# Cross-attention and ternary feed-forward on one core: fill products for TensorE in the last steps, hidden rounding on ScalarE there, and a reordered drain

## The edit

Twelve products per step that nobody reads are put on TensorE in steps 60 to 63 (three at each place where g products stood), nine at the start of step 64, and eight at the end of each step from 64 on. The rounding of the hidden row (`h_round`) moves from VectorE to ScalarE (`round_h`) in steps 60 to 65. In the drain steps from 65 on, VectorE does the second normalisation of one batch ahead of the hidden product of the other, and a down-projection's sum of step 64 moves into step 65; GpSimd's two scale steps change places there. The first transposes of the probabilities in step 64 wait for the first 12 heads alone. The last batch's hidden row is rounded, converted, transposed and copied in two halves, in two PSUM banks.

```diff
+        def last_ht(half):
+            return (free_ps[0], v_ps)[half][:, :].bitcast(BF16)[:, 0:HIDDEN // 2]
...
-                hidden_scale()
+                if i <= BATCHES:
+                    hidden_scale()
                 second_scales()
+                if i > BATCHES:
+                    hidden_scale()
...
-                        act.activation(ht[:, :], ht_ps, ACT.Copy)\
-                            .then_inc(ht_copied, 1)
+                        if i - 4 < BATCHES - 1:
+                            act.activation(ht[:, :], ht_ps, ACT.Copy).then_inc(ht_copied, 1)
+                        else:
+                            act.activation(ht[:, 0:256], last_ht(0), ACT.Copy).then_inc(ht_copied, 1)
+                            act.wait_ge(ht_ready, i - 2)
+                            act.activation(ht[:, 256:512], last_ht(1), ACT.Copy).then_inc(ht_copied, 1)
+
+                def round_h():
+                    b, e = i - 3, (j + 1) % 2
+                    if runs(b) and not next_group(i) and runs(i - 2):
+                        act.wait_ge(hscale_done, b + 1)
+                        act.wait_ge(hw_done, b)
+                        act.activation(hr, hh, ACT.Copy, scale=hscale[:, e:e + 1], bias=ROUND).then_inc(h_rounded, 1)
...
-                        act.activation(hw[:, :], hr, ACT.Copy, bias=-ROUND).then_inc(hw_done, 1)
+                        if b < BATCHES - 1:
+                            act.activation(hw[:, :], hr, ACT.Copy, bias=-ROUND).then_inc(hw_done, 1)
+                        else:
+                            act.activation(hw[:, 0:256], hr[:, 0:256], ACT.Copy, bias=-ROUND).then_inc(hw_done, 1)
+                            act.wait_ge(h_rounded, b + 2)
+                            act.activation(hw[:, 256:512], hr[:, 256:512], ACT.Copy, bias=-ROUND).then_inc(hw_done, 1)
...
                 exp_scores(0, 0, 12)
                 copy_ht()
                 copy_v(*fills[1]) if fills else None
+                if scored:
+                    round_h()
                 copy_x2t()
...
                 gate_tanh()
+                if not scored:
+                    round_h()
                 whole_h()
...
                 def h_round():
+                    if not next_group(i) and runs(i - 2):
+                        return
...
-                    dve.tensor_scalar(hr, hh, hscale[:, e:e + 1], ROUND, ALU.mult, ALU.add).then_inc(h_rounded, 1)
+                    if i - 3 < BATCHES - 1:
+                        dve.tensor_scalar(hr, hh, hscale[:, e:e + 1], ROUND, ALU.mult, ALU.add).then_inc(h_rounded, 1)
+                    else:
+                        for m in range(2):
+                            part = slice(m * 256, (m + 1) * 256)
+                            dve.tensor_scalar(hr[:, part], hh[:, part], hscale[:, e:e + 1], ROUND, ALU.mult, ALU.add)\
+                                .then_inc(h_rounded, 1)
...
+                if drain and i > BATCHES and hidden:
+                    h_silu()
+                if drain and i > BATCHES:
+                    late_down()
+                if drain and i > BATCHES and second:
+                    x2_norm()
...
+                if drain and i > BATCHES and second:
+                    x2_round()
+                if drain and i > BATCHES and hidden:
+                    h_times_up()
...
+            def keep_busy(n):
+                for m in range(n):
+                    pe.matmul(G_BANK[1][:, 0:GCOLS], at_hi[:, m, :], ctx_hi[:, 0:GCOLS], start=True, stop=True)
...
                         make_g(G_BANK[n % 2], 1 - p, k * GH + n)
+                    elif runs(i) or n < 3:
+                        if n == 0 and runs(i) and next_group(i - 1):
+                            pe.wait_ge(g_copied, i * GH)
+                        if i <= BATCHES:
+                            keep_busy(3)
...
-                            pe.wait_ge(p_ready, b * 2 + 2)
+                            pe.wait_ge(p_ready, b * 2 + (2 if runs(i) else 1))
                         elif n == 1:
+                            if not runs(i):
+                                pe.wait_ge(p_ready, b * 2 + 2)
...
                 make_up()
+                if not runs(i):
+                    keep_busy(8)
```

More of the change, by code:

```diff
@@ L511, in step @@
                 extra, fills = more_fills(i)
+                scored = runs(i)
                 def copy_pt(n):
@@ L722, in h_times_up @@
                     dve.wait_ge(hdeq_done, i - 2)
+                    if not next_group(i - 1):
+                        dve.wait_ge(h_rounded, i - 3)
                     dve.scalar_tensor_tensor(hh, up_ps[:, :], hdeq[:, e:e + 1], gs, ALU.mult, ALU.mult)\
@@ L827, in add_down, with late_down, down_rows @@
                 def add_down():
-                    b = i - 4
+                    down_rows(i - 4)
+                def late_down():
+                    if i == BATCHES + 1:
+                        down_rows(i - 5)
+                def down_rows(b):
                     if runs(b):
@@ L928, in step @@
                     s_reciprocal(1, 12, HEADS)
-                if second and drain:
+                if i == BATCHES and second:
                     x2_stats()
-                if second and drain:
+                if i == BATCHES and second:
                     x2_mean()
-                if hidden and drain:
+                if i == BATCHES and hidden:
                     h_silu()
-                if hidden and drain:
+                if i == BATCHES and hidden:
                     h_times_up()
-                if second and drain:
+                if i == BATCHES and second:
@@ L948, in step @@
                     h_scale()
-                if second and drain:
+                if i == BATCHES and second:
                     x2_scale()
-                if second and drain:
+                if i == BATCHES and second:
                     x2_round()
-                if hidden and drain:
+                if i == BATCHES and hidden:
                     h_round()
-                if drain:
+                if i == BATCHES:
                     add_y()
-                if drain:
+                if drain and i > BATCHES and second:
+                    x2_stats()
@@ new lines, in step @@
+                if drain and i > BATCHES and second:
+                    x2_mean()
+                if drain and i > BATCHES and hidden:
+                    h_silu()
+                if drain and i > BATCHES:
+                    late_down()
+                if drain and i > BATCHES and second:
+                    x2_norm()
+                if drain and i > BATCHES and second:
+                    x2_max()
+                if drain and i > BATCHES and second:
+                    x2_step()
+                if drain and i > BATCHES and second:
+                    x2_scale()
@@ new lines, in step @@
+                if drain and i > BATCHES and second:
+                    x2_round()
+                if drain and i > BATCHES and hidden:
+                    h_times_up()
+                if drain and i > BATCHES and hidden:
+                    h_max()
+                if drain and i > BATCHES and hidden:
+                    h_step()
+                if drain and i > BATCHES and hidden:
+                    h_scale()
+                if drain and i > BATCHES and hidden:
+                    h_round()
@@ L1055, in transpose_h @@
                     b = i - 4
-                    if runs(b):
+                    if b == BATCHES - 1:
+                        for m in range(4):
+                            if m % 2 == 0:
+                                pe.wait_ge(hw_done, b + 1 + m // 2)
+                            last = pe.transpose(last_ht(m // 2)[:, m % 2 * TOKENS:(m % 2 + 1) * TOKENS],
+                                                hw[:, m * 128:(m + 1) * 128], ident_bf[:, :])
+                            if m % 2 == 1:
+                                last.then_inc(ht_ready, 1)
+                    elif runs(b):
                         pe.wait_ge(hw_done, b + 1)
@@ L1153, in make_down @@
                         for m in range(4):
+                            if m == 2 and i == BATCHES + LAG - 1:
+                                pe.wait_ge(ht_copied, i - 2)
                             last = pe.matmul(down_ps, ht[:, m * 128:(m + 1) * 128],
```

## What the kernel has to compute

```python
def _act_quant(x):
    scale = 127.0 / jnp.clip(jnp.max(jnp.abs(x), axis=-1, keepdims=True), 1e-05)
    xq = jnp.clip(jnp.round(x * scale), -128.0, 127.0) / scale
    return x + jax.lax.stop_gradient(xq - x)
def _bitlinear(x, w):
    return jnp.einsum('bsi,oi->bso', _act_quant(x), _weight_quant(w))
...
# attention: sim = q k^T * 64**-0.5; attn = softmax(sim); out = (attn v) Wo + bo
gate = jax.nn.silu(_bitlinear(x, w_gate))
up = _bitlinear(x, w_up)
return _bitlinear(gate * up, w_down)
...
x = x + attention(layernorm(x), ctx_768)
x = x + feed_forward(layernorm(x))
```

## Where the time went without the edit

| | us |
|---|---|
| median of 3 runs | 678.52 (677.87 to 678.87) |
| profiled execution, its own time | 680.3 |
| span of the profiled execution | 678.6 |
| busy in the span: TensorE matmuls / VectorE / ScalarE / GpSimd | 640.1 / 608.2 / 569.3 / 496.2 |
| mean granted TensorE clock, share of full | 0.983 |
| granted clock 560 to 610 us / 620 to 650 us / 650 to 660 us / 670 to 679 us | 1.00 / 0.91 to 0.93 / 0.67 / 0.50 |

### Its profile

One profiled execution on the slowest core, in us unless ns is written; L12 is line 12 of the kernel. 1 busy time (PEld: TensorE's weight loads), 2 busy tenths in 40 slices (PEclk: granted clock), 3 DMA queues, 4 the chain that ended last, 5 costly groups with the idle time before them and its releaser, 6 DMA issues.

```text
span 678.6 us, 15066 instructions
## 1 busy us (share of the span) xinstructions
PE 640.1 (94%) x4538; PEld 561.7 (83%) x4538; DVE 608.2 (90%) x1637; ACT 569.3 (84%) x1274; POOL 496.2 (73%) x778
## 2 busy tenths in 40 slices
PE   8899999999999999999999999999999999998873
PEld 8788888888888888888888888888888888886662
DVE  6967999999999999999999999999999999999975
ACT  5787998898898889888988988898889888986443
POOL 1577878778887877788788778877877887784430
PEclk9999999999999999999999999999999999999877
DMA  6466536464554656555365645536564553555200
GB/s 220 139 172 171 171 112 190 136 176 139 137 171 115 189 142 177 139 146 172 101 186 151 189 123 164 152 109 182 155 182 135 162 149 106 156 156 150 70 22 16
DMA packets 172303, 98.88 MB, mean 146 GB/s; under 512 B 5824, under 2 KB 165440, under 8 KB 172224
## 3 DMA queue, kind: packets, MB, share of 16 engines
q1 hardware_dynamic: 172224, 97.93, 50.7%
HBM read 53.34 MB, written 44.56 MB: 144 GB/s over the span
## 4 chain that ended last, share of the span: by engine, by line
PE 39%; ACT 19%; DVE 16%; POOL 15%; issue 11%; DVEq 0%; ACTq 0%; POOLq 0%
PE score_ps L1104 12%; POOL prob L429 10%; PE free_ps L1086 7%; POOL g_lo L422 5%; ACT prob L555 4%; ACT g_hi L502 3%; ACT prob_t L518 3%; ACT g_full L526 3%; PE v_ps L1040 2%; PE v_ps L1042 2%; PE v_ps L1041 2%; ACT vst L534 2%; DVE hbuf L723 2%; DVE hmax L728 2%; DVE prob L802 2%
## 5 line engine op out<-in xcount | busy, mean ns | idle before, releaser
L422 POOL TENSOR_TENSOR g_lo<-g_full,g_hi 128x308 fp32r<-128x308 f32 x240 | 196.3, 818 | 111.6 <-ACT g_full L526 111.4
L429 POOL TENSOR_TENSOR prob<-prob,rowrcp 128x924 f32<-128x924 f32 (+1 forms) x128 | 159.0, 1262 | 8.2 <-DVE rowrcp L811 8.2
L1104 PE MATMUL score_ps<-vp,prob_t 128*128 128x128 f32 (+1 forms) x1280 | 158.5, 281 | 4.4 <-DVE prob L802 4.4
L1104 PEld LDWEIGHTS score_ps<-vp,prob_t 128*128 128x128 f32 (+1 forms) x1280 | 152.9, 197 | 5.2 <-DVE prob L802 5.2
L518 ACT ACTIVATE prob_t<-free_ps 128x512 f32<-128x512 f32 (+1 forms) x192 | 95.7, 532 | 35.3 <-PE free_ps L1086 35.3
L806 DVE TENSOR_REDUCE rowsum<-prob 128x12 f32<-128x924 f32 (+1 forms) x128 | 100.7, 786 | 9.7 <-ACT prob L555 9.6
L1086 PE MATMUL free_ps<-ident,prob 128*128 128x128 f32 (+1 forms) x640 | 94.0, 277 | 13.3 <-POOL prob L429 8.3
L555 ACT ACTIVATE prob<-prob,rstd 128x924 f32<-128x924 f32 (+1 forms) x128 | 103.4, 808 | 3.1 <-DVE prob L802 3.1
L795 DVE TENSOR_REDUCE rowmax<-score_ps 128x12 f32<-128x924 f32 (+1 forms) x128 | 101.1, 790 | 1.6 <-PE score_ps L1132 1.6
L802 DVE TENSOR_TENSOR prob<-score_ps,rowmax 128x924 f32<-128x924 f32 (+1 forms) x128 | 101.1, 790 | 0.1
L534 ACT ACTIVATE vst<-v_ps 122x512 f32<-122x512 f32 (+1 forms) x158 | 95.6, 605 | 4.4 <-PE v_ps L1042 4.3
(11 more groups left out here) (119 smaller groups left out, 1530.0 us busy)
## 6 DMA issues: line engine op xcount, KB each, us to landing
vp<-vp_dram SPq DMA_DIRECT2D x64, 576.0 KB, 4.6
vp_dram<-vst SPq DMA_DIRECT2D x64, 308.0 KB
vp_dram<-vst SPq DMA_DIRECT2D x32, 256.0 KB
vp_dram<-vst SPq DMA_DIRECT2D x32, 180.0 KB
xt_in<-xt_dram SPq DMA_DIRECT2D x16, 256.0 KB, 4.8
x_in<-x_dram SPq DMA_DIRECT2D x16, 256.0 KB, 4.9
vp_dram<-vst SPq DMA_DIRECT2D x32, 128.0 KB
out_dram<-out_sb SPq DMA_DIRECT2D x16, 256.0 KB, 4.8
```

Source lines behind the costliest of these rows:

```text
L422: pool.tensor_tensor(lo, g_full[:, n % 2, :].rearrange("p (b k) -> p b k", b=GROUP), hi.bitcast(F32), ALU.subtract).then_inc(g_split, 1)
L429: pool.tensor_tensor(part, part, rowrcp[:, j % 2, h0:h1].unsqueeze(2) .broadcast_to([128, h1 - h0, KEYS]), ALU.mult).then_inc(p_ready, 1)
L1104: last = pe.matmul(y_ps, prob_t[0:P_ROWS[c], c, :], vp[0:P_ROWS[c], s, c, :], start=(c == 0), stop=(c == P_CHUNKS - 1))
```

## On the chip

New time over old: 0.988, so faster.

| | us |
|---|---|
| kernel before, 4 runs | 678.19 (677.10 to 678.87) |
| changed kernel, 4 runs | 669.96 (669.49 to 671.09) |
| ratio, with its 95% interval | 0.988 (0.9864 to 0.9896) |
| span of the profiled execution, before and after | 678.6, 667.6 |

The changed kernel is 8.2 us faster by the medians.

What follows compares the result with a forecast made beforehand. VectorE and TensorE were taken to bind in turn in steps 60 to 63. Gains of 5.9 + 2.7 - 1.7 (fills) + 1.9 (drain) = 8.8 us gave 669.7 us, between 666.5 and 673.0.

Steps and rivals of the forecast that it cites:

- VectorE binds, 8.6 us a step once the rounding is gone: Steps 60 to 63: VectorE's own work is 10.95 us less 1.07 us idle and 1.28 us rounding, 8.6 us.
- The fills are what brings the clock back, and the clock pays: Steps 60 to 63: 12 unread TensorE products per step hold the clock, attention product 2.50 us instead of 4.12 us.
- A step with a slow product gains 2.3 us: Last scoring steps: a slow-product step gains 2.3 us, a fast-product one 1.3 us.
- 5.9 us were forecast before the fills' cost: Gain over three of the last scoring steps: 2.3 + 1.3 + 2.3 us.
- The 1.28 us are VectorE's work: Steps 60 to 63: rounding the hidden activations takes VectorE 1.28 us, which moving it to ScalarE saves.
- The fills cost 1.7 us: Fills queued ahead of down-projection and scores, three of them 0.42 us, cost 1.7 us over four steps.
- The step into the drain gains 2.7 us: The fourth step gains the rounding and a faster attention product, about 2.7 us.
- The drain gains 1.9 us: Drain: normalisation first and the last row in halves together gain 1.9 us.
- the forecast ones (0.9 and 1.0 us): Drain: last x2 rounding about 0.9 us earlier; halved last conversions with their transposes and products gain 1.0 us.

## Afterwards

### Why the prediction was right on the time and wrong on a cause

**The time.** It was forecast at 669.7 us (666.5 to 673.0) and measured at 669.96 us against 678.19 us. The main cause of the gain is that the rounding of the hidden row left VectorE's place behind GpSimd's multiplication in the last four scoring steps: with that edit alone the kernel took 671.51 us against 677.64 us, 6.1 us of the 8.2 us. The rest is the drain: the kernel with the rounding moved gained another 1.8 us (to 669.71 us) from the reordered drain, the earlier start of the last probability transposes and the last row in halves together. How close the forecast came was in part luck, as the end of this section shows.

**VectorE binds, 8.6 us a step once the rounding is gone: right.** A step is the distance between two attention sums. With the rounding alone moved, steps took 8.46 us, and with the whole change 8.50 us, with VectorE busy 9.86 us of 10 from 630 to 640 us.

**The fills are what brings the clock back, and the clock pays: wrong.** The prediction took the slow attention products (4.12 us instead of 2.50 us) for a cause of their own, to be cured by the unread products (fills) on TensorE. With these alone, the granted clock was 1.00 to 650 us and the attention products of steps 61 to 63 took 2.50 us, but the kernel took 677.05 us against 677.64 us (ratio 0.9994, 0.9974 to 1.0015), as VectorE still needed 9.8 us a step. And without any of them, the rest of the change had a clock of 1.00 to 650 us and took 669.71 us, no more than with them (669.96 us). In the kernel before TensorE waited 1.46 to 1.47 us for VectorE ahead of each of these products, slow and fast alike. With the rounding on ScalarE, or earlier on VectorE, it waited 0.48 us ahead of the products of steps 62 and 63, and the clock stayed at 1.00 to 650 us, so the low clock went with the wait. That the wait alone decides is not shown: with the fills it was 1.37 us in step 63 and the clock stayed up too. The Trainium skill, in TensorE: Matmul & The Clock Gate, section "What's actually happening", says that a throttled clock is the default and that activity releases it. The run with the fills alone agrees (1.00 instead of 0.93 from 640 to 650 us). With the rounding alone moved, TensorE was busy 6.32 of those 10 us, less than the 7.40 us of the kernel before, and the clock was 1.00 without any fill.

**A step with a slow product gains 2.3 us: right for that trace, too much for the median.** In the two traces step 63 went from 10.95 to 8.50 us, and steps 61 to 63 together from 31.7 to 26.1 us, 5.6 us where 5.9 us were forecast before the fills' cost. But the profiled execution of before took 680.3 us at a mean granted clock of 0.983, and 13 further runs of that kernel lay between 676.66 and 680.42 us: the one at 0.983 took 680.42 us, the six at 0.989 and 0.990 took 676.66 to 677.06 us. So the executions with more of the low clock are the longer ones, and the traced one was of these: the traces show 11.0 us of gain and the medians 8.2 us. Which products were slow in the other runs is not on record.

**The 1.28 us are VectorE's work: half wrong.** The rounding itself takes 0.48 us; about 0.8 us on average were time held up behind GpSimd's multiplication of the probabilities. With that one call moved ahead of the multiplication and left on VectorE, it took 0.48 us and the kernel 673.68 us against 678.46 us. So 4.8 us can be had without ScalarE; taking the 0.48 us off VectorE as well shortened the steps from 8.86 to 8.46 us and the step into the drain from 8.43 to 7.24 us. The Trainium skill, in SBUF — State Buffer, section "Who interferes with whom", says that VectorE in a 2-port mode and GpSimd share a port pair as an exclusive lock, that whichever issues first holds it for its whole instruction, and that `tensor_scalar` can be such an instruction. The traces agree: the rounding took 0.48 us ahead of the multiplication, and behind its start it ended 2.0 us after that start. In step 62 of the kernel before that was 0.27 us after the end of the first of GpSimd's two instructions (1.74 us), and the second took 0.88 us, against 0.70 us where the rounding came first.

**The fills cost 1.7 us: wrong.** From the attention sum of step 59 to that of step 64, the whole change took 42.60 us with them (610.88 to 653.48) and 42.10 us without (611.04 to 653.14): 0.5 us, 0.3 us of it in step 61. The other steps grew by 0.04 to 0.07 us, as VectorE set them.

**The step into the drain gains 2.7 us: too small. The drain gains 1.9 us: right without the fills.** In the traces that step fell from 10.35 to 6.63 us, 3.7 us. Without fills it was 7.24 us with the rounding alone and 6.58 us with the drain edits too; the earlier start of the transposes is one of these edits, and its share was not measured by itself. The drain, from the sum of step 64 to the last output sum, fell from 12.62 to 11.09 us, 1.5 us. Between the two kernels without fills it fell from 12.97 to 10.98 us, 2.0 us: the rounding of the last normalised row (x2) started 3.61 instead of 4.59 us behind the sum, and from there to the end it took 7.37 instead of 8.38 us. Both gains are about the forecast ones (0.9 and 1.0 us). The fills gave nothing there: at the upper clock they held the last transposes up by 0.4 us (662.80 to 663.21 us). With fills and the rounding moved but the drain as before, eight of them took 2.40 us at the lower clock in the traced execution, and the median was 672.62 us, 1.1 us above that with the rounding alone, though two of its four runs, at a higher mean clock, took about as long (671.59 and 671.72 us).

So the forecast came out by errors that offset each other. On the traces, steps 61 to 63 with the fills gave 5.60 us instead of 5.9 - 1.7 = 4.2 us, the step into the drain 3.72 us instead of 2.7 us, and the drain 1.53 us instead of 1.9 us. With 0.14 us ahead of them that is 11.0 us, not 8.8 us. The medians show 8.2 us because the traced execution of the kernel before lay 2.1 us above its median and that of the changed kernel 0.5 us below.

### What to carry to other kernels

An instruction whose mean differs between two stretches of one trace (0.48 us and 1.28 us here) deserves the question what else ran then, before its whole length is counted as work; moving it ahead of its rival on the other engine may give most of what moving it away gives (4.8 us and 6.1 us here). The low clock of TensorE beside a binding VectorE was a symptom here: see first whether the wait that thins TensorE's work goes away. And compare the profiled execution's own time with the median before its slowest steps are priced.

### What the runs showed of the hardware

The hold-up between VectorE and GpSimd is recorded as busy time of the instruction that is held up, with no idle time before it: VectorE's three roundings from 622 to 654 us in the kernel before took 1.06 to 1.39 us, with 0.0 us of idle time before them. The end was steady, 2.0 us behind GpSimd's start, for starts of the rounding from 0.62 us (642.14 and 642.76, before) to 0.98 us (621.68 and 622.66, fills alone) after GpSimd's. The two-instruction multiplication of GpSimd took 2.57 us with the rounding among it and 2.39 us without.

TensorE's clock stayed at its upper level with TensorE busy 6.32 us in a stretch of 10 us with the rounding moved (1.00 from 640 to 650 us); it was 0.93 in that stretch of the kernel before, with 7.40 us busy. What exactly decides between the two levels is left open by these runs.
